# First stage: normalised rows by ScalarE, both roots in one power, the running sum carried by one row, another order of the slot

### What is the reference?

```python
h = layernorm(x)
q, k, v = split(rms_norm(h) @ w_qkv.T, 3)
q, k = rms_norm(q), rms_norm(k)
w = exp(k)
y = sigmoid(q) * cumsum(w * v) / (cumsum(w) + 1e-6)     # sums along the 1024 rows
u, g = split(y @ w_swiglu.T, 2)
x = x + h + (u * silu(g)) @ w_out.T
```

### What was edited?

ScalarE makes the normalised rows (`scale * x + bias` with one activation each for the block's input and for the residual base), where VectorE made both and GpSimd added the second. The two inverse roots come from one power of two columns. The last row of each tile's cumulative sum is copied out by ScalarE (partitions 96 to 127), moved by a small transfer from partition 127 to partition 0, and added by GpSimd to the first row of the next tile of the sequence ahead of the triangle matmul; the accumulator and the matmul with ones go. The steps of a slot are in another order on each engine, and the depths differ. Most removed lines and lines that change a buffer's index alone are cut.

```diff
@@ buffers @@
-        s1_h, s1_hn = take(2, D), take(2, D)
+        s1_hn = take(2, D)
...
-        s1_acc = take(B, 2 * D)
+        s1_carry = take(B, 2 * D)
@@ -363,9 +363,20 @@
                 sp.wait_ge(s5_wq, n + 1)
                 sp.dma_start(io["w5_quantised"][:, n * W5P:(n + 1) * W5P], w5_q).then_inc(w5_out, 16)
+            def carry(t, s):
+                sp.wait_ge(s1_cc, ordinal(t, s, done=1))
+                sp.dma_start(s1_carry[0:1, s], s1_carry[P - 1:P, s]).then_inc(s1_cin, 16)
+
             sp.sem_inc(w5_out, 16)
+            for s in range(B):
+                carry(0, s)
             attention_weights(0)
+            for s in range(B):
+                carry(1, s)
             mlp_weights(0)
+            with sp.Fori(2, T - 1) as t:
+                for s in range(B):
+                    carry(t, s)
             for l in range(LAYERS):
                 if l == 0:
                     sp.wait_ge(s1_f, B)
@@ -432,46 +443,49 @@
             def s1(t, s):
...
+                n, q, c, y, g, o = (t, s), back(t, s, 1), back(t, s, 2), back(t, s, 3), back(t, s, 4), back(t, s, 5)
+                if valid(*q):
+                    a, b = q
+                    wait(pe, s1_hT_ok, ordinal(a, b, done=1))
+                    wait(pe, s1_kv, ordinal(a, b, 2, done=1))
+                    for dst, lo, m in ((bank[2 * (b % 2)], 0, 512), (bank[2 * (b % 2) + 1], 512, 256)):
+                        for k in range(KD):
+                            mm = pe.matmul(dst[:, 0:m], s1_hT[:, k], s1_wqkv[:, k, lo:lo + m],
+                                           start=k == 0, stop=k == KD - 1)
+                    mm.then_inc(s1_qkv, 1)
+                if valid(*o):
+                    wait(pe, s1_sT_ok, ordinal(*o, done=1))
+                    for k in range(KD):
+                        mm = pe.matmul(bank[7][:, 0:D], s1_sT[:, k], s1_wo[:, k], start=k == 0, stop=k == KD - 1)
+                    mm.then_inc(s1_out, 1)
+                if valid(*y):
+                    wait(pe, s1_y_ok, ordinal(*y, done=1))
+                    wait(pe, s1_hT_ok, ordinal(*q, done=1) if valid(*q) else B * T)
                     turn(bank[6], s1_y).then_inc(s1_yps, 1)
...
+                if valid(*c):
+                    a, b = c
+                    if isinstance(a, int) and a == 0:
+                        wait(pe, s1_kv, ordinal(a, b, done=1))
+                    else:
+                        wait(pe, s1_row, ordinal(a, b, B, done=1))
+                    wait(pe, s1_cc, ordinal(a, b, 1, done=1))
+                    pe.matmul(bank[4][:], tri[:], s1_wkv[:, b % 2], start=True, stop=True).then_inc(s1_cum, 1)
+                if valid(*g):
+                    wait(pe, s1_sg_ok, ordinal(*g, done=1))
+                    wait(pe, s1_x, ordinal(*g, 1, done=1))
                     turn(bank[7], s1_sg).then_inc(s1_sps, 1)
...
+                if valid(*n):
+                    wait(pe, s1_hn_ok, ordinal(*n, done=1))
+                    wait(pe, s1_yT_ok, ordinal(*n, 3, done=1))
+                    turn(bank[6], s1_hn[:, s % 2]).then_inc(s1_hps, 1)
+                if valid(*y):
+                    wait(pe, s1_yT_ok, ordinal(*y, done=1))
+                    wait(pe, s1_sg_ok, ordinal(*y, 1, done=1))
                     for k in range(KD):
                         mm = pe.matmul(bank[5][:], s1_yT[:, k], s1_wug[:, k], start=k == 0, stop=k == KD - 1)
                     mm.then_inc(s1_ug, 1)
...
+
+            tiles(pe, 5, s1)
             def s2(l, t, s):
@@ -793,39 +807,55 @@
         def _(act):
             def s1(t, s):
...
+                n, h, q, c, y, g = (t, s), back(t, s, 1), back(t, s, 2), back(t, s, 3), back(t, s, 4), back(t, s, 5)
+                if valid(*q):
+                    a, b = q
+                    wait(act, s1_qkv, ordinal(a, b, done=1))
+                    wait(act, s1_rr, ordinal(a, b, B, done=1))
+                    for j in range(2):
+                        i = act.activation(s1_sq[:, j], bank[2 * (b % 2)][:, j * D:(j + 1) * D], ACT.Square,
...
+                    i.then_inc(s1_ss, 1)
+                if valid(*y):
+                    wait(act, s1_yps, ordinal(*y, done=1))
                     act.copy(s1_yT, bank[6][:, 0:D].rearrange("p (k n) -> p k n", k=2)).then_inc(s1_yT_ok, 1)
...
+                if valid(*g):
+                    wait(act, s1_sps, ordinal(*g, done=1))
                     act.copy(s1_sT, bank[7][:, 0:D].rearrange("p (k n) -> p k n", k=2)).then_inc(s1_sT_ok, 1)
...
+                if valid(*q):
+                    a, b = q
+                    hold(act, s1_hn_ok, ordinal(a, b, done=1), held)
+                    act.activation(X[:, a, b], X[:, a, b], ACT.Identity, bias=rs[:, b, 4:5],
+                                   scale=rs[:, b, 7:8]).then_inc(s1_xh, 1)
+                if valid(*h):
+                    wait(act, s1_hps, ordinal(*h, done=1))
                     act.copy(s1_hT, bank[6][:, 0:D].rearrange("p (k n) -> p k n", k=2)).then_inc(s1_hT_ok, 1)
...
+                if valid(*q):
+                    a, b = q
                     wait(act, s1_rr, ordinal(a, b, done=1))
                     wait(act, s1_y_ok, ordinal(a, b, 2, done=1))
...
                     act.activation(s1_wkv[:, b % 2, 0:D], bank[2 * (b % 2)][:, D:2 * D], ACT.Exp,
...
+                if valid(*y):
+                    wait(act, s1_ug, ordinal(*y, done=1))
+                    wait(act, s1_sg_ok, ordinal(*y, 1, done=1))
+                    act.activation(s1_tg, bank[5][:, D:2 * D], ACT.Tanh, scale=0.5).then_inc(s1_tg_ok, 1)
+                if valid(*c):
+                    a, b = c
+                    wait(act, s1_y_ok, ordinal(a, b, done=1))
+                    if not (isinstance(a, int) and a == 0 and b == 0):
+                        u = a * B + b
+                        wait(act, s1_cin, (min(u, B * (T - 1)) if isinstance(u, int) else u) * 16)
+                    act.copy(s1_carry[96:P, b], bank[4][96:P, :]).then_inc(s1_cc, 1)
+                if valid(*n):
+                    hold(act, s1_rs_ok, ordinal(*n, done=1), held)
+                    if valid(*q):
+                        hold(act, s1_hps, ordinal(*n, 2, done=1), held)
+                    act.activation(s1_hn[:, s % 2], X[:, t, s], ACT.Identity, bias=rs[:, s, 5:6],
+                                   scale=rs[:, s, 3:4]).then_inc(s1_hn_ok, 1)
+
+            tiles(act, 5, s1)
             def s2(l, t, s):
@@ -1028,40 +1058,13 @@
         def _(dve):
             def s1(t, s):
...
                 if valid(t, s):
                     hold(dve, x_in, t * 16 + 16, held)
...
+                    if not (isinstance(t, int) and t == 0):
+                        hold(dve, s1_rs_ok, ordinal(t, s, B, done=1), held)
+                    dve.bn_stats(st[:, s], X[:, t, s]).then_inc(s1_st_ok, 1)
                     hold(dve, s1_st_ok, ordinal(t, s, done=1), held)
...
+                    dve.bn_aggr(mv[:, s], st[:, s]).then_inc(s1_mv_ok, 1)
                 a, b = back(t, s, 5)
                 if valid(a, b):
                     wait(dve, s1_tg_ok, ordinal(a, b, done=1))
@@ -1071,16 +1074,35 @@
                     wait(dve, s1_t2, ordinal(a, b, done=1))
                     dve.scalar_tensor_tensor(s1_sg, s1_sg, 0.5, bank[5][:, 0:D], ALU.mult,
                                              ALU.mult).then_inc(s1_sg_ok, 1)
...
+                a, b = back(t, s, 6)
                 if valid(a, b):
+                    wait(dve, s1_out, ordinal(a, b, done=1))
+                    wait(dve, s1_xh, ordinal(a, b, done=1))
+                    dve.tensor_tensor(X[:, a, b], bank[7][:, 0:D], X[:, a, b], ALU.add).then_inc(s1_x, 1)
                     hold(dve, s1_x, ordinal(a, b, done=1), held)
...
                     hold(dve, s1_st2, ordinal(a, b, done=1), held)
...
+                a, b = back(t, s, 3)
+                if valid(a, b):
+                    wait(dve, s1_cum, ordinal(a, b, done=1))
+                    wait(dve, s1_yps, ordinal(a, b, 1, done=1))
+                    dve.tensor_scalar(s1_den, bank[4][:, 0:D], 1e-6, None, ALU.add).then_inc(s1_d, 1)
+                    wait(dve, s1_d, ordinal(a, b, per=3, done=1))
...
+                    wait(dve, s1_d, ordinal(a, b, per=3, done=2))
+                    dve.reciprocal(s1_rec, s1_den).then_inc(s1_d, 1)
+                    wait(dve, s1_d, ordinal(a, b, per=3, done=3))
+                    dve.tensor_tensor(s1_y, bank[4][:, D:2 * D], s1_rec, ALU.mult).then_inc(s1_y_ok, 1)
+                a, b = back(t, s, 2)
+                if valid(a, b):
+                    wait(dve, s1_w, ordinal(a, b, done=1))
...
                 a, b = back(t, s, 8)
                 if valid(a, b):
                     wait(dve, s1_rs2, ordinal(a, b, done=1))
...
                                       ALU.subtract, ALU.mult).then_inc(s1_f, 1)
             tiles(dve, 8, s1)
@@ -1498,52 +1520,45 @@
             def s1(t, s):
...
                 a, b = back(t, s, 2)
                 if valid(a, b):
```

(133 more changed lines are left out.)

8 lines of the change are left out of this document (removed).

### Where does the old version spend its time?

The page is one execution under the profiler, slowest core; times in us unless marked ns, Lnnn a source line. Parts: engine busy times, 40 slices in busy tenths (PEclk is TensorE's granted clock), DMA queues, the critical chain, the costliest instruction groups (busy, mean ns, idle before and its releaser), DMA issues.

```text
span 2688.6 us, 36435 instructions
## 1 busy us (share of the span) xinstructions
PE 2463.0 (92%) x11036; PEld 1502.7 (56%) x11036; DVE 1786.2 (66%) x3249; ACT 972.6 (36%) x2605; POOL 1614.4 (60%) x1411
## 2 busy tenths in 40 slices
PE   6888899999987999899999979998988888759998
PEld 3444466666654555466666645555555555436665
DVE  5888677777761333577777733335588888768886
ACT  2333255656551111456555631113222222112322
POOL 5666587777760112577777721114488877757774
PEclk9999999999997999999999989998999999869999
DMA  5000000000001000100000010010000000000000
GB/s 176 8 0 0 6 10 10 8 10 8 6 8 68 24 27 28 46 11 8 10 8 10 7 35 19 27 30 4 0 1 0 0 1 34 0 0 16 12 11 24
DMA packets 52350, 47.92 MB, mean 18 GB/s; under 512 B 4968, under 2 KB 49712, under 8 KB 51504
## 3 DMA queue, kind: packets, MB, share of 16 engines
q1 hardware_dynamic: 52272, 46.97, 5.6%
HBM read 23.64 MB, written 6.55 MB: 11 GB/s over the span
## 4 chain that ended last, share of the span: by engine, by line
PE 63%; POOL 14%; DVE 10%; issue 9%; DMA 1%; POOLq 1%; ACT 1%; SPq 0%; DVEq 0%; ACTq 0%
PE bank L517 12%; PE bank L590 10%; PE bank L662 7%; PE bank L600 6%; PE bank L510 5%; PE bank L490 5%; PE bank L500 5%; PE bank L560 4%; POOL arena L305 3%; POOL arena L1664 3%; DVE arena L1047 2%; PE bank L522 2%; PE bank L649 2%; PE bank L682 2%; DVE arena L1038 1%
## 5 line engine op out<-in xcount | busy, mean ns | idle before, releaser
L1558 POOL TENSOR_TENSOR arena<-arena 128x512 f32<-128x512 f32 x256 | 266.4, 1042 | 195.1 <-DVE arena L1114 195.1
L517 PE MATMUL bank<-arena 128*128 128x512 f32 x768 | 374.1, 612 | 5.1 <-DVE arena L1155 4.2
L590 PE MATMUL bank<-arena 128*128 128x512 f32 (+1 forms) x704 | 323.7, 605 | 1.0 <-DVE F L1137 1.0
L305 POOL TENSOR_TENSOR arena<-arena,F 128x2048 f32<-128x2048 f32 x56 | 257.8, 4612 | 96.6 <-PE bank L662 86.7
L662 PE MATMUL bank<-arena,ident 128*128 128x512 f32 x512 | 248.2, 630 | 53.8 <-DVE arena L1295 23.0
L840 ACT ACTIVATE arena<-arena 128x256 f32<-128x256 f32 x512 | 255.9, 502 | 88.0 <-DVE arena L1109 87.1
L1103 DVE TENSOR_TENSOR arena<-bank,arena 128x512 f32<-128x512 f32 x256 | 175.1, 684 | 129.1 <-PE bank L490 129.1
L1224 DVE SCALAR_TENSOR_TENSOR arena<-bank,arena 128x512 f32<-128x512 f32 x96 | 71.7, 748 | 255.1 <-ACT arena L904 255.1
L904 ACT ACTIVATE arena<-bank,arena 128x512 f32<-128x512 f32 x96 | 65.9, 687 | 431.8 <-PE bank L590 431.8
L590 PEld LDWEIGHTS bank<-arena 128*128 128x128 f32 (+1 forms) x704 | 134.2, 193 | 146.0 <-issue 139.6
L517 PEld LDWEIGHTS bank<-arena 128*128 128x128 f32 x768 | 138.7, 194 | 130.1 <-issue 125.4
(11 more groups left out here) (177 smaller groups left out, 5003.6 us busy)
## 6 DMA issues: line engine op xcount, KB each, us to landing
X<-in_x SPq DMA_DIRECT2D x8, 512.0 KB, 3.9
arena<-F SPq DMA_DIRECT2D x64, 64.0 KB
arena<-F SPq DMA_DIRECT2D x16, 256.0 KB
out<-X SPq DMA_DIRECT2D x8, 512.0 KB, 2.9
arena<-F SPq DMA_DIRECT2D x64, 63.5 KB
arena<-F SPq DMA_DIRECT2D x16, 254.0 KB
arena<-in_wqkv SPq DMA_DIRECT2D x2, 1536.0 KB, 7.2
arena<-in_w SPq DMA_DIRECT2D x2, 1386.0 KB, 10.0
```

The lines of the kernel that those rows point to most:

```text
L305: eng.tensor_tensor(prod[:, at].rearrange("p i (d c) j -> p i d (c j)", d=D4), ps.unsqueeze(2).broadcast_to([P, 2, D4, C4 * I4]), vs.unsqu ...
L517: mm = pe.matmul(dst, s2_hT[:, k], wqkv[:, k, lo:lo + 512], start=k == 0, stop=k == KD - 1)
L590: mm = pe.matmul(bank[b + 2 * (j % 2)][0:n, :], w1[:, k, c:c + n], s3_hT[:, k], start=k == 0, stop=k == KD - 1)
L1558: pool.tensor_tensor(pr[:, p], pr[:, p], rsm[:, p].unsqueeze(2).broadcast_to([P, 2, 2 * P]), ALU.mult).then_inc(s2_nm, 1)
```

### How fast was the old version?

| what | value |
|---|---|
| time, median of 3 runs | 2691.67 us (2689.44 to 2691.71) |
| profiled execution, its own time | 2690.41 us |
| span of that execution in the trace | 2688.6 us |
| granted TensorE clock, mean | 0.963 |
| busy share of the span | TensorE 92%, VectorE 66%, GpSimd 60%, ScalarE 36% |
| last row tile of the first stage begins to be written | 313.7 us after the start |

### What happened to the run time?

The edit saved 2.5% of the run time.

| what | before | after |
|---|---|---|
| time, median of four runs | 2690.56 us (2689.32 to 2691.71) | 2623.61 us (2623.15 to 2624.12) |
| ratio | | 0.9751, 95% interval 0.9734 to 0.9768 |
| span of the profiled execution | 2688.6 us | 2622.2 us |
| granted TensorE clock, mean | 0.963 | 0.961 |
| first and last row tile of the first stage begins to be written | 65.7 and 313.7 us | 65.5 and 249.3 us |

The change takes off 66.95 us, where 40 were forecast. The last row tile of the stage comes 64.4 us earlier; the other 2 us of the span lie behind it, in stages that the diff does not touch, and are not explained here. The first row tile comes at the same time, so that the whole gain is in what follows it.

A forecast was written before the change was run, and what follows sets the result against it. It took a ring of waits to bound the first stage before, TensorE after: 7.0 us plus half a microsecond of waits, 1.6 us gained a slot, 51 us over 32 tiles, counted as 40; 2651 us, between 2631 and 2678.

The forecast's parts named there:

- That the slot was a ring, not a full engine: First stage: no engine full; waits run through VectorE statistics, seven GpSimd operations, normalising and running sum, 9.17 us a slot.
- That ScalarE's rows cut the ring: First stage: ScalarE, busy 32 of 100 us, makes the normalised rows, so VectorE stops waiting for its own tile's roots.
- TensorE ... falls to about 7.0: First stage: TensorE's work a slot falls from 8.0 us to about 7.0 without the matmul with ones.
- half a microsecond of waits left: Waits added to TensorE's 7.0 us in the first stage: slot 7.5 to 7.6 us, a gain of 1.6 us.
- Over 32 tiles ... I count on 40: First stage: 51 us gained over 32 tiles, counted as 40 because filling and draining run at other rates.
- The matmul with ones, 1.02 us: First stage: dropping this matmul takes 1.02 us a tile off TensorE, from 15.3 us over 15 tiles.
- ScalarE takes the rows, one power makes both roots: First stage: VectorE loses 1.36 and 0.62 us a tile, to about 5.6; ScalarE gains some 1.6, staying under 5.
- The other side, a ring of 10 us through the carry: Slower case, chance 0.08: row, small transfer and ScalarE's late normalising close a 10 us slot ring, ending near 2718 us.
- the ring through the row: New first-stage ring: running sum, reciprocal, product, GpSimd's row, next running sum; 6 to 7 us, at or below TensorE's 7.0.

### Why the gain was larger than forecast

The direction was right, and so was it that a ring of waits set the slot before and TensorE would set it after. The step that failed is a term of the sum: TensorE's time in a slot, taken as 7.0 us of work and half a microsecond of waits, where it measured 6.69 us and none. The main cause of the gain is that the ring was opened, by the order of the steps: that alone, in the kernel before, gave 43.8 of the 66.95 us. The rest is mostly the matmul with ones, which is worth 16.4 us once the ring is open.

- **That the slot was a ring, not a full engine: right, and it is the main cause.** The ring went through VectorE's order of work: statistics, GpSimd's chain of roots, normalising, the running sum's four operations, 9.17 us a turn. Its part on GpSimd, in the chain of the kernel before, runs from the statistics (line 1052) to the normalising operation at 113.84 us:

```profile
108.98 0.43 DVE arena L1052
...
109.94 0.22 POOL arena L1511
...
112.25 0.57 POOL arena L1516
```

  Moving the statistics of the next tile ahead of the running sum's operations, alone and in the kernel before, brought the slot to 7.72 us and the time from 2690.1 to 2646.35 us: 43.8 us, of which 7.9 lie in the ramp, where the whole change takes off 66.95 beside its own runs of before. Leaving out the matmul with ones alone, with the ring closed, left the slot at 9.27 us and took off 5 us.
- **That ScalarE's rows cut the ring: not what the runs show.** The forecast gave the cut to ScalarE, which makes the normalised rows, and did not speak of the order of the steps. With the statistics moved and the rows still made by VectorE the ring was open, and with the rows put back on VectorE in the changed kernel it stayed open (slot 8.07 us). So the order is enough; whether ScalarE's rows would have cut the ring in the old order was not tried. From the order alone to the changed kernel with the matmul with ones back in place of the carry (the other steps reordered, the rows on ScalarE, one power) the slot goes from 7.72 to 7.54 us, and the carry, which saves the matmul with ones, takes it to 6.69.
- **"TensorE ... falls to about 7.0" and "half a microsecond of waits left": wrong, and this is the miss.** The slot is 6.69 us with no wait in it. The forecast took TensorE's busy time before, 87.5 of 100 us, as 8.0 us of work a slot. But at 9.23 us a slot there are 10.8 slots in 100 us, and at 7.55 us of work each (one slot of a gapless chain, below) they hold 82 us of work, not 87.5. The records fit this: a transpose is recorded with 0.27 to 0.29 us in both kernels, but in a gapless chain the next begins after 0.11 us; where TensorE then has to wait, the rest of the record counts as busy too. That this makes up the whole difference was not tested. The Trainium skill, page "Perfetto Trace Analysis", section "Identifying the Most-Contended Engine", calls matmul busy time no good measure of how close a kernel is to the roofline, because pipelined instructions look smaller in the trace; here the busy time was larger than the work, by 5 us in 100. The number stood in the trace of before: near the end of the stage, where TensorE has its inputs ready, its chain runs without a gap.

```profile
286.64 0.11 PE bank L430
286.75 0.11 PE bank L431
286.86 1.72 PE bank L455 x4
288.58 0.11 PE bank L430
288.69 0.11 PE bank L431
288.80 0.87 PE bank L464 x4
289.67 2.58 PE bank L470 x8
292.25 0.11 PE bank L430
292.36 0.11 PE bank L431
292.46 0.86 PE bank L444 x2
293.32 0.87 PE bank L447 x2
```

  That is one whole slot of before: 1.72 + 0.87 + 2.58 + 0.86 + 0.87 and six times 0.11 make 7.56 us; less the matmul with ones (line 447) it is 6.69, the slot measured after. The gain of a slot is 9.23 less 6.69, 2.54 us, where 1.6 were forecast.
- **"Over 32 tiles ... I count on 40": the count was about right, in part by luck.** The cut from 51 to 40 us was not worked out; forty microseconds at 1.6 are 25 slots. The pipeline is full in 24 slots; 24 times 2.54 is 61.0 us, and the interval from the first to the last row tile fell by 64.2 us (248.0 to 183.8); the other 3 us were not traced. The ramp gave nothing: the first row tile comes at 65.5 us, before at 65.7, because TensorE waited for the first carry, whose transfer came behind all loads of the rows, as the chain of the kernel after shows (the load, the 2 KB transfer, ScalarE's copy that waits for it, the triangle). With ones and accumulator in place of the carry the first tile came at 60.7 us. Some 3 us of the ramp, an estimate, went to the clock: TensorE idled 3.35 us before the triangle at 37.54, and from there to 43.7 us the granted clock was 0.52; the triangle took 2.04 us, where 0.86 is usual, and the next product 3.31, where 1.72 is.

```profile
28.26 3.77 DMA X<-in_x
...
33.08 3.66 DMA arena<-arena
...
36.81 0.59 ACT arena L850
...
37.54 2.04 PE bank L472 x2
```

- **The matmul with ones, 1.02 us: 0.86.** Put back into the changed kernel with GpSimd's accumulator, in place of the carry, it made the slot 7.54 us and the time 2640.04 us, 16.4 more; the 4.8 us that the ramp gained there are already taken off.
- **ScalarE takes the rows, one power makes both roots: needed, and argued too thinly.** With the rows made by VectorE again the slot was 8.07 us and the time 2655.77 us: one of the two operations took 1.36 us instead of 0.40 when it began beside GpSimd's row. With two powers again the slot was 8.04 us and the time 2656.47 us. The forecast put VectorE at 5.6 us a slot, with more than a microsecond of room, and said little of GpSimd. After the change VectorE is busy 89.7 of 100 us, 6.0 us a slot, and GpSimd, with its gaps, had some 0.7 us left (it waits 15.3 us over 21 tiles). Both only just fit under TensorE's 6.69; one step undone makes its engine the bound. ScalarE's three operations came to 1.79 us where 1.6 were forecast, and GpSimd's row to 1.30 for 1.32; neither sets the slot.
- **The other side, a ring of 10 us through the carry: did not come.** Where GpSimd waits before its row, VectorE's product is what ends it (15.3 us over 21 tiles), not the transfer, and none of these waits reaches TensorE. The forecast's own terms for the ring through the row, 1.76, 1.32, 1.0 and seven steps of a third to half a microsecond, add to 6.4 to 7.6 us and not to the 6 to 7 it stated; that ring does not show in the chain.

### What carries over to other kernels?

When no engine is full, look in the chain of waits for a ring through one engine's order of work, and first try to move the operation that starts the long detour: here that alone gave 43.8 of 66.95 us, while taking a matmul off TensorE gave 5 with the ring closed and 16.4 once it was open. Read what an engine will need when it becomes the bound from a stretch in which it runs without gaps, not from its busy share while it waits. Before moving work between engines, add up every engine's slot with the gaps between dependent steps; a small transfer that others wait for needs a place in a queue's program where no bulk load stands ahead of it and where its own wait holds up no load behind it.

### What did the hardware show that was not expected?

- VectorE's normalising operation over 128x256 took 0.40 us alone and 1.36 us when it began during GpSimd's addition, and this although the addition touched one partition; it ended 0.15 us after GpSimd did. The Trainium skill, page "SBUF — State Buffer", section "Who interferes with whom", says that VectorE's `tensor_scalar` can enter a mode in which it needs a pair of ports that it shares with GpSimd, and that who comes second is blocked for the whole instruction; the trace agrees in that VectorE's operation did not end before GpSimd's.
- GpSimd's addition of 512 columns took as long for one row as for 128: 1.30 us for 1x512, 1.32 for 128x512.
- After TensorE's wait of 3.35 us in the ramp of the changed kernel, its first triangle took 2.04 us where 0.86 is usual, the four transposes behind it 0.21 each where 0.11 is usual, and the next product 3.31 where 1.72 is usual. The granted clock from 37.5 to 43.7 us was 0.52, the lower of its two levels (1.2 and 2.4 GHz), and 1.00 from 43.8 us; from 24 to 37 us TensorE had been busy 8.86 of 13 us. In the kernel before without the matmul with ones the clock was 0.95 from 100 to 200 us with TensorE busy 84.8 us, and in the changed kernel with the rows made by VectorE it was 1.00 with 84.9; what makes the difference is not shown.
- The same transfer of 2 KB took 1.7 us in the median and 3.66 at the first carry; with the first carries moved ahead of the late loads, one right behind the weights took 10.69.
